# Second attention of a four-layer kernel: scores computed again in transposed form instead of transposing the probabilities

**Profile.** How to read it: one execution, slowest core, us unless ns; L and a number is a source line. 1 busy time by engine, 2 the same in 40 slices (tenths; PEclk the granted TensorE clock), 3 DMA queues, 4 the chain that set the end, 5 groups by cost and what they waited for, 6 DMA issues and landing times. The chain is left out here.

```text
span 4076.5 us, 82051 instructions
## 1 busy us (share of the span) xinstructions
PE 3580.4 (88%) x24716; PEld 3291.5 (81%) x24716; DVE 2955.8 (73%) x5523; ACT 2804.1 (69%) x5843; POOL 1745.4 (43%) x1239
## 2 busy tenths in 40 slices
PE   5999999999999999999857798999989999974994
PEld 4888888988889888899746687888878878864994
DVE  4777777777778777777569588788887887863553
ACT  4777777777777777777612487787777778743773
POOL 2666666665666666666600311201102011006665
PEclk9999999999999999999988899999999999986997
DMA  4656656556565565655510100000000000024663
GB/s 136 171 137 155 162 142 178 140 156 162 131 181 143 153 164 133 173 153 145 132 48 17 57 1 26 26 1 26 1 26 26 2 26 2 4 85 184 226 226 118
DMA packets 247966, 425.46 MB, mean 104 GB/s; under 512 B 53168, under 2 KB 220080, under 8 KB 241968
## 3 DMA queue, kind: packets, MB, share of 16 engines
q1 hardware_dynamic: 203456, 356.81, 30.9%
q10 hardware_dynamic: 40960, 54.56, 5.1%
q0 software_dynamic: 3072, 8.39, 0.6%
HBM read 176.86 MB, written 39.32 MB: 53 GB/s over the span
## 5 line engine op out<-in xcount | busy, mean ns | idle before, releaser
L412 POOL TENSOR_TENSOR a_pt_lo<-a_pt_lo,a_pt_hi 128x768 fp32r<-128x768 f32 (+1 forms) x512 | 1012.4, 2010 | 674.9 <-ACT a_pt_hi L592 674.9
L1471 DVE TENSOR_TENSOR a_pt_lo<-a_ps_t,a_pt_hi 128x384 fp32r<-128x384 f32 (+1 forms) x1024 | 571.9, 585 | 183.2 <-ACT a_pt_hi L1412 181.9
L1412 ACT CAST a_pt_hi<-a_ps_t 128x384 fp32r<-128x384 f32 (+1 forms) x1024 | 469.7, 515 | 162.5 <-PE a_ps_t L1334 160.2
L697 DVE CUSTOM_DVE_ANT_0 a_prob<-a_ps_s,a_mask 128x832 f32<-128x832 f32 x512 | 506.7, 1012 | 95.9 <-PE a_ps_s L427 50.4
L686 DVE STREAM_TRANSPOSE a_prob<-a_prob 128x1664 f32<-128x1664 f32 x256 | 486.0, 1899 | 55.9 <-ACT a_prob L597 35.5
L1334 PE MATMUL a_ps_t<-a_ident,a_prob 128*128 128x128 f32 x3328 | 498.0, 284 | 26.2 <-DVE a_pt_lo L1471 15.5
L1489 DVE CUSTOM_DVE_ANT_0 a_prob<-a_ps_s,a_mask 128x804 f32<-128x804 f32 x512 | 486.7, 988 | 42.6 <-PE a_ps_s L1327 20.3
L597 ACT ACTIVATE a_prob<-a_prob,a_negmax 128x1664 f32<-128x1664 f32 x256 | 432.0, 1688 | 113.1 <-DVE a_negmax L704 82.9
L425 PE MATMUL a_ps_o<-a_pt_hi,a_v_hi 128*128 128x256 f32 x1664 | 484.5, 291 | 20.3 <-POOL a_pt_lo L412 19.4
L1334 PEld LDWEIGHTS a_ps_t<-a_ident,a_prob 128*128 128x128 f32 x3328 | 375.1, 144 | 128.4 <-DVE a_pt_lo L1471 91.4
L426 PE MATMUL a_ps_o<-a_pt_hi,a_v_lo 128*128 128x256 f32 x1664 | 473.0, 284 | 0.0
(11 more groups left out here) (278 smaller groups left out, 8725.4 us busy)
## 6 DMA issues: line engine op xcount, KB each, us to landing
a_pt_lo<-a_prob SPq DMA_DIRECT2D x1536, 104.0 KB, 3.0
a_pt_lo<-a_prob ACTq DMA_DIRECT2D x512, 104.0 KB, 3.2
f_w_raw<-in_w SPq DMA_DIRECT2D x23, 1536.0 KB, 6.4
f_w_raw<-in_w SPq DMA_DIRECT2D x23, 768.0 KB, 8.1
a_wq_g<-in_wq SPq DMA_DIRECT2D x32, 512.0 KB, 3.7
a_wo_g<-in_wo SPq DMA_DIRECT2D x32, 512.0 KB, 3.6
ctx_own<-in_ctxT SPq DMA_DIRECT2D x8, 1664.0 KB, 8.2
a_ctx_lo<-ctx_own SPq DMA_DIRECT2D x8, 1664.0 KB, 8.6
```

Of the source, the lines that this page charges most:

```text
L412: nc.gpsimd.tensor_tensor(lo, f(lo), f(hi), ALU.subtract).then_inc(pt_low, 1)
L697: nc.vector.tensor_tensor_reduce(prob[head % SIDES][:, q, k].rearrange("p (c k) -> p c k", c=2), ps_s[:, 2 * c:2 * c + 2, 0:CW0], maskt[:, ...
L1412: nc.scalar.copy(pt_hi[head % 2][:, k0:k0 + w, q * P:(q + 1) * P], ps[:, 0:w * P].rearrange("p (k s) -> p k s", k=w)).then_inc(high_ok, 1)
L1471: nc.vector.tensor_tensor(pt_lo[head % 2][:, k0:k0 + w, q * P:(q + 1) * P], ps_t[:, bank, 0:w * P].rearrange("p (k s) -> p k s", k=w), f(p ...
```

**Starting point.**

- time, median of 3 runs: 4079.55 us (4074.56 to 4081.53)
- profiled execution: 4078.58 us, span 4076.5 us
- PE busy over the span: 3580.4 us (88%)
- DVE busy: 2955.8 us (73%)
- ACT busy: 2804.1 us (69%)
- POOL busy: 1745.4 us (43%)
- PE, DVE, ACT, POOL in 2500 to 3000 us: 462.9, 401.8, 381.2, 71.0 us
- granted TensorE clock, whole span and 2500 to 3000 us: 0.952, 0.98

**Computes.**

```python
def _L1_xattn_ref(query, key, value, mask, Wq, Wk, Wv, Wo):
    G, Hpg, dh = 4, 4, 16
    Q = (query @ Wq).reshape(b, q_len, G, Hpg, dh)
    K = (key @ Wk).reshape(b, kv_len, G, dh)
    V = (value @ Wv).reshape(b, kv_len, G, dh)
    Q = Q / math.sqrt(dh)
    scores = jnp.einsum('bqghd,bkgd->bghqk', Q, K)
    rel = jnp.arange(kv_len)[None, :] - jnp.arange(q_len)[:, None]
    scores = scores + m * rel[None, None, None]          # m: slopes of the heads
    scores = jnp.where(mask[:, None, None, None, :], scores, neg)
    w = jax.nn.softmax(scores, axis=-1)
    out = jnp.einsum('bghqk,bkgd->bqghd', w, V)
    return out.reshape(b, q_len, G * Hpg * dh) @ Wo
...
x = x + _L1_xattn_ref(_layernorm(x, axis=-1), ctx_2048, ctx_2048, mask_BxS2_bf1, ...)
```

**Modification.** A batch now goes by 8 pairs of heads. TensorE computes the scores by rows (16 products of 402 keys per pair) for the maximum alone, which VectorE reduces from PSUM. The maxima are sent by DMA into a further row of the queries' tile. TensorE then computes the scores a second time with the keys as rows (13 products of 128 keys by 512 queries), the maximum subtracted by that further row; ScalarE takes the exponential from PSUM, with the mask as its bias. No probability is transposed. Of the 13 key blocks, nine are split: a high part by a copy on ScalarE (blocks 0 to 2) or by VectorE's maximum of the block with itself (3 to 8), a low part by a subtraction on GpSimd. The last four are multiplied in plain f32. The sum of a row comes out of a column of ones beside the values. Each engine has an order of its own, sorted by a number given to each step. In PSUM two banks hold row scores, four column scores, one is for preparation, one for the output.

```diff
+ROWS = 4 * HD1
+TOP, OFF = ROWS + 4, ROWS + 5
+FAR = 2.0 ** 100
+PAIR = 2 * S
...
+    pairs, begin = NH1 // 2, 24
+    LEAD = 2.5
...
+    for n in range(pairs):
+        at = KT * n
+        for j in range(16):
+            put("pe", at - 18.3 + 0.8 * j, "rows", n, j)
+            put("dve", at - 17.5 + 0.8 * j, "max", n, j)
+        for j in range(2):
+            put("dve", at - 11.85 + 6.4 * j, "top", n, j)
+            put("sp", at - 11.8 + 6.4 * j, "top", n, j)
+        for c in range(KT):
+            put("pe", at + c - LEAD, "columns", n, c)
+            put("act", at + c + 0.5, "exp", n, c)
+            put("pe", at + 13.7 + (0.65 * c if c < SPLIT else 0.65 * SPLIT + 1.2 * (c - SPLIT)), "pv", n, c)
+        put("act", at + 4.2, "high", n, 0)
+        put("dve", at + 6.8, "high", n, 1)
+        put("dve", at + 9.8, "high", n, 2)
+        for j, low in enumerate((5.7, 8.6, 11.5)):
+            put("pool", at + low, "low", n, j)
+        put("act", at + 25.3, "take", n)
...
+UNITS = [range(0, 3), range(3, 6), range(6, 9), range(9, 13)]
+SPLIT, WHOLE = 9, 4
+HIGH = {"act": (0,), "dve": (1, 2)}
...
+        prob = sb("prob", [P, SPLIT, PAIR])
+        prob_whole = [sb(f"prob_whole{i}", [P, WHOLE, PAIR]) for i in range(2)]
+        prob_hi, prob_lo = (sb(n, [P, SPLIT, PAIR], F32R) for n in ("prob_hi", "prob_lo"))
...
+        ps_s = ctx.enter_context(nc.psum_tensor("a1_ps_s", [P, SBANKS, BANK], F32))
+        ps_c = ctx.enter_context(nc.psum_tensor("a1_ps_c", [P, CBANKS, BANK], F32))
+        ps_t = ctx.enter_context(nc.psum_tensor("a1_ps_t", [P, BANK], F32))
         ps_o = ctx.enter_context(nc.psum_tensor("a1_ps_o", [P, BANK], F32))
...
+                    elif kind == "top":
+                        sp.wait_ge(top_ok, (nb * PAIRS + n) * 2 + j + 1)
+                        stand(sp, sp_passed)
+                        for q in range(QT):
+                            sp.dma_start(f(qq[n // 2 % 2][TOP:TOP + 1, n % 2 * 2 + j, q * P:(q + 1) * P]),
+                                         f(top[:, n % 2, j * QT + q:j * QT + q + 1])).then_inc(top_in, 16)
...
+                    elif kind == "low":
+                        high_of(pool, nb * PAIRS + n, j)
+                        k = units(j)
+                        nc.gpsimd.tensor_tensor(prob_lo[:, k, :], prob[:, k, :], f(prob_hi[:, k, :]),
+                                                ALU.subtract).then_inc(low_ok, 1)
...
+                    elif kind == "rows":
...
+                        g, i = n // 2, n % 2 * 2 + j // (QT * CHUNKS)
+                        q, c = j // CHUNKS % QT, j % CHUNKS
+                        if n % 2 == 0 and j == 0:
+                            is_free(pe, part, b, ("qt", g, QT - 1, nxt), 1)
+                        pe.wait_ge(scored, (nb * PAIRS + n) * ROWSETS + j + C)
+                        nc.tensor.matmul(ps_s[:, j % SBANKS, 0:CW], qq[g % 2][0:OFF + 1, i, q * P:(q + 1) * P],
+                                         kk[g % 2][0:OFF + 1, c * CW:(c + 1) * CW],
+                                         start=True, stop=True).then_inc(rows_full, 1)
+                    elif kind == "columns":
+
+                        g = n // 2
+                        if j == 0:
+                            pe.wait_ge(top_in, (nb * PAIRS + n) * 64 + 64)
+                        pe.wait_ge(exp_ok, nb * CHUNK + n * KT + j + C)
+                        nc.tensor.matmul(ps_c[:, (n * KT + j) % CBANKS, :], kk[g % 2][0:TOP + 1, j * P:(j + 1) * P],
+                                         qq[g % 2][0:TOP + 1, n % 2 * 2:n % 2 * 2 + 2, :].rearrange("p h s -> p (h s)"),
+                                         start=True, stop=True).then_inc(columns_full, 1)
                     elif kind == "pv":
 
                         if j == 0:
-                            pe.wait_ge(taken, b * NH1 + n + C)
+                            pe.wait_ge(taken, nb * PAIRS + n + C)
+                        unit = unit_of(j)
+                        if j == UNITS[unit][0]:
+                            if unit < 3:
+                                pe.wait_ge(low_ok, (nb * PAIRS + n + 1) * 3 + unit + 1)
+                            else:
+                                pe.wait_ge(exp_ok, nb * CHUNK + n * KT + KT + C + CBANKS - 1)
                             if n == 0:
-                                pe.wait_ge(v_split, (b + 1) * G1 + C)
-                        is_free(pe, part, b, ("turn", 2 * n + 1, j, 0), 1)
-                        for k in KGROUPS[j]:
-                            v = vv[:, k, :, :, :].rearrange("p g c d -> p (g c d)")
-                            nc.tensor.matmul(ps_o[:, 0:S], v, pt_hi[n % 2][:, k, :], start=k == 0, stop=False)
-                            mm = nc.tensor.matmul(ps_o[:, 0:S], v, pt_lo[n % 2][:, k, :], start=False,
-                                                  stop=k == KT - 1)
-                        mm.then_inc(pv_done, 1)
-                    elif kind == "rows":
-
-                        pe.wait_ge(inv_step, b + 1)
-                        for i in range(2):
-                            for q in range(QT):
-                                at = (q * HPG1 + 2 * n + i) * G1
-                                mm = nc.tensor.transpose(ps[:, i * S + q * P:i * S + (q + 1) * P],
-                                                         inv_rows[:, at:at + G1, :].rearrange("p g r -> p (g r)"),
-                                                         ident[:, :])
-                        mm.then_inc(bank_full, 1)
+                                pe.wait_ge(v_ok, nb * 4 + unit + 1 + C)
+                        first = n // (PAIRS // 2)
+                        v = vv[:, j, first:first + G1, :, :].rearrange("p g c d -> p (g c d)")
+                        if unit < 3:
+                            nc.tensor.matmul(ps_o[:, :], v, prob_hi[:, j, :], start=j == 0, stop=False)
+                            mm = nc.tensor.matmul(ps_o[:, :], v, prob_lo[:, j, :], start=False, stop=False)
+                        else:
+                            mm = nc.tensor.matmul(ps_o[:, :], f(v), prob_whole[n % 2][:, j - SPLIT, :], start=False,
+                                                  stop=j == KT - 1)
+                        if j == UNITS[unit][-1]:
+                            mm.then_inc(pv_done, 1)
...
                     elif kind == "exp":
-                        head, q = divmod(n, QT)
-                        act.wait_ge(negmax_ok, nb * TILES + n + 1)
+                        if n == 0 and j == 0:
+                            act.wait_ge(bias_ok, nb + 1 + C)
+                        unit = unit_of(j)
+                        if j == UNITS[unit][0]:
+                            if unit < 3:
+                                act.wait_ge(low_ok, (nb * PAIRS + n) * 3 + unit + 1)
+                            else:
+                                act.wait_ge(pv_done, (nb * PAIRS + n - 2) * 4 + 4 + CP)
+                        act.wait_ge(columns_full, nb * CHUNK + n * KT + j + 1)
+                        to = prob[:, j, :] if unit < 3 else prob_whole[n % 2][:, j - SPLIT, :]
+                        nc.scalar.activation(to, ps_c[:, (n * KT + j) % CBANKS, :], ACT.Exp,
+                                             bias=bias[:, j:j + 1], scale=1.0).then_inc(exp_ok, 1)
+                    elif kind == "high":
+                        k = units(j)
+                        act.wait_ge(pv_done, (nb * PAIRS + n - 1) * 4 + j + 1 + CP)
+                        act.wait_ge(exp_ok, nb * CHUNK + n * KT + k.stop + C + CBANKS - 1)
+                        nc.scalar.copy(prob_hi[:, k, :], prob[:, k, :]).then_inc(high_act, 1)
...
-                    elif kind == "turn":
-                        w, k0 = len(KGROUPS[j]), KGROUPS[j][0]
-                        head, q = divmod(n, QT)
-                        bank = ring.bank(part, step)
-                        dve.wait_ge(high_ok, (b * TILES + n) * 4 + j + 1)
-                        nc.vector.tensor_tensor(pt_lo[head % 2][:, k0:k0 + w, q * P:(q + 1) * P],
-                                                ps_t[:, bank, 0:w * P].rearrange("p (k s) -> p k s", k=w),
-                                                f(pt_hi[head % 2][:, k0:k0 + w, q * P:(q + 1) * P]),
-                                                ALU.subtract).then_inc(bank_free[bank], 1)
                     elif kind == "max":
-                        if n == 0:
-                            dve.wait_ge(mask_ok, nb + 1 + C)
-
-                        if n >= PROBS:
-                            is_full(dve, part, b, ("turn", n - PROBS, 3, 0))
-                        elif nxt and part:
-                            is_full(dve, part, b, ("turn", TILES - 2 + n, 3, 0))
-                        else:
-                            dve.wait_ge(bank_full, ring.before(part, b) + C)
-                        for c in range(2):
-                            dve.wait_ge(scores_full, (nb * TILES + n) * 2 + c + 1)
-                            stand(dve, dve_passed)
```

(145 more changed lines are left out.)

349 lines of the change are left out of this document (173 added, 176 removed).

**Outcome.** The edit cost 1.0% of the run time.

| | before | after |
|---|---|---|
| median | 4078.94 us (4 runs) | 4117.93 us (4 runs, 4113.96 to 4127.99) |
| ratio | | 1.010, 95% interval 1.008 to 1.0121 |
| span of the profiled execution | 4076.5 us | 4112.2 us |

The account below looks back on a forecast made before the run. TensorE was taken to bound the second attention: 125 us of products plus about 15 us slack make 140 us per batch against 165.6, 8 x 25.6 = 205 us saved, less 5, giving 3880 us, between 3800 and 3975.

Parts of the forecast that it names:

- 16 high parts of 1536 at 1.75 us: VectorE in the second attention, per batch: 16 high parts, 1536 columns wide, estimated at 1.75 us each.
- none passes TensorE: Per batch, VectorE, ScalarE (about 105 us) and GpSimd (87 us plus 15 to 20) were each to stay below TensorE.
- 3.6 us for a low part: GpSimd in the second attention: a 1536-column low part takes 3.6 us, 24 of them 87 us per batch.
- TensorE's work before, put at 150 us per batch: Second attention before: transposes 62 us, value products 53 us, scores 35 us, together 150 of 165.6 us.
- 125 us forecast: TensorE's products per batch after the change: scores 35 and 25 us, value products 36 and 29 us.
- The coupling term: Four engines in fixed orders, two row-score banks, one split-exponential buffer: TensorE's slack stays about 15 us, 140 us per batch.
- The start: Beginning of the second attention: 5 us taken off the 205 us saved, for a longer start and end.
- The plain f32 products: TensorE's value products of the second attention: 32 in plain f32 per batch, 0.9 us each, 29 us.
- The maxima: VectorE in the second attention, per batch: 128 maxima of 402 at 0.57 us each.
- The way to the other side: GpSimd slows to 5 us per low part, single buffers chain: batch 172 us, time about 4130 us; chance of slower 0.10.

**Why the prediction was wrong.**

The forecast was 3880 us, 200 us less: 25.6 us in each of eight batches, from a sum of TensorE's products, less 5 us for a longer start and end. The kernel took 4118 us, 39 us more.

- **The main cause, shown.** The change puts the high parts of six of nine split key blocks on VectorE, as a maximum of two inputs, and all the low parts on GpSimd. The two engines exclude each other on these operations: a high part took 1.75 us alone and 1.62 us plus the whole overlap otherwise, 2.67 us on average and 4.99 at most. The row maxima queue behind it, TensorE stops for up to 3.5 us and runs at 1.2 GHz for some microseconds after. With these high parts on ScalarE the kernel took 3959.7 us, and with GpSimd's low parts cut to an eighth of their columns 3959.4 us: each end of the conflict, taken away alone, gives back 158 us of the 238 between forecast and result, and the granted clock inside the attention rises from 0.92 to 0.97. By the traces, TensorE's same products then take 139.5 us of a steady batch (one with another behind it) in place of 149.6, and its idle time falls from 17.7 to 10.2 us.
- **The step that failed: "16 high parts of 1536 at 1.75 us", and "none passes TensorE".** The 1.75 us was right for VectorE alone, as was 3.6 us for a low part (3.48 measured). But the two were summed as independent engines. 16 high parts took 42.7 us of a batch (341.2 / 8) instead of 28. That VectorE was still not full, 361 of 500 us, was no comfort: it held the two row-score banks while it was blocked.
- **A second step that failed: TensorE's work before, put at 150 us per batch.** This is the sum of the busy times of three groups of products, the transposes (62), the value products (53) and the scores (35). The groups overlap: with the 27 us of the preparation of keys, queries and values, which the sum left out, they would make 177 us, where TensorE was busy for 156. Counted from each product's start to the next one's (or to its own end, where nothing follows), the three took about 133 us in the trace, the transposes about 50. The products after the change were priced by such distances, and that sum was good: 125 us forecast, about 128 measured. So the products that went were worth 5 us more than those that came, not 25; with the high parts on ScalarE, where the same products took about 119 us, 15.
- **The coupling term.** The prediction said that the two banks stop TensorE while VectorE makes a high part, and left TensorE's slack at 15 us per batch. The path was right: with four row banks these waits nearly vanished, though VectorE was blocked less often in that run as well. The size was not far off either, 12.7 us idle before and 17.7 after. What had no term is what the stalls do to the work itself: at the lower clock the same products held TensorE for 10 us more of a batch. That this is the clock is by the durations, a 512-wide product 0.43 us from start to start at the lower level against 0.23; no run held the clock fixed.
- **The start.** The first batch was to come 21 us earlier (25.6 less 5). It closed 49 us later, and still 30 us later with the high parts on ScalarE. The first product with the values came 38 us after the first score product in place of 14, at a granted clock of 0.53 in place of 0.93 from 2300 to 2350 us.
- **What was right.** The plain f32 products: 0.9 us forecast; measured are two instructions that start 0.43 us apart, and behind them a row product recorded as 0.40 us longer than otherwise (0.75 against 0.35). They weren't the loss: with those four blocks in one fp32r pass the kernel took 4148.3 us, 30 us more. The maxima, 0.57 us, were exact.
- **The way to the other side** was named with the sign turned round: GpSimd was to slow beside a busy VectorE, to 5 us per low part. GpSimd stayed at 3.48 us, and it was VectorE that waited. That its 4130 us lies near the 4118 measured is luck. It was read as an unlikely tail, though both operations stood in the diff, each reading two SBUF tensors, on orders that start one right behind the other: a high part's end releases the low part that then blocks the next high part.
- **What stays open.** Of the 200 us expected, about 120 came (3959.7 against 4081.7) once the conflict was gone. In the two traced executions it was 112 us up to the last batch's end, and the rest divides so: 51 us are the first batch (30 us late instead of 21 early), 36 us the seven others, which gained 20.4 us each instead of 25.6. Why the clock falls so far when TensorE gets less work isn't explained by any run; an order that keeps high and low parts from meeting was not tried.

**What to carry to other kernels.**

Before work is shared out between VectorE and GpSimd, ask of each pair of operations on SBUF that can run at the same time whether they exclude each other, as a maximum of two inputs or a copy on VectorE and a subtraction on GpSimd did here. If so, add their durations up instead of laying them side by side, and look at who queues behind the loser. A copy in place of the two-input operation is shorter (0.95 us against 1.75) but was blocked as well, up to 4.19 us. The copies on ScalarE stayed clear of it, and so did VectorE's maxima, which read PSUM alone.

When a sum of one engine's work before is set against a sum after, measure both the same way. Busy times of interleaved groups overlap, so they must not be added; distances from start to start may be. Check the sum against the engine's busy time over the same batch.

When an engine near the limit is made idler in pieces, price it at the clock it will then get: here, less work on TensorE went with a lower clock and a slower kernel twice.

**What the runs showed of the hardware.**

- The exclusion works both ways: whichever began first ran on. In the kernel with the change the longest low part, 4.91 us against a median of 3.47, began at 3640.2 us, just behind a high part on VectorE (3640.1) that took its 1.75 us and so ran first; the difference is 1.44 us. The row maxima, which read PSUM, never stretched (514 to 579 ns over 1024), GpSimd busy or not. A fp32 copy to fp32r of 128 x 1536 on VectorE took 0.95 us alone, the maximum of two inputs 1.75 us, a copy on ScalarE 1.48 us.
- With 20 us per batch of f32 products taken away, by estimate from the products' durations, the granted clock fell from 0.92 to 0.81 (time 4117.9 to 4148.3 us), and from 0.97 to 0.82 where most of TensorE's long stalls were gone (3959.7 to 4027.6 us). TensorE's busy time per steady batch stayed at 147.7 against 149.6 us and 142.1 against 139.5: the lower clock ate what was saved. The Trainium skill, "TensorE: Matmul & The Clock Gate", Part 1, says that a block sets the clock by how busy TensorE has been; these runs agree in direction. That the price can be more than the work saved is what they show.
